# Routing stretch of a fused attention and expert kernel: bf16 warming matmuls, and the gates' one-hots before a split of weights

## The diff under test

The warming after the ranks, in the table of rows, after it and ahead of the expert loop is done by `keep_hot`, a matmul of a bf16 matrix of ones with 256 columns of bf16 numbers, in place of transposes; two of the places are new, and the warming behind the gate matmuls is gone. On VectorE the gates' one-hots stand ahead of `first_lo(8, 10)`.

```diff
-WARM_RANK = 20
-WARM_ROWS = 10
-WARM_SPLIT = 8
+HOT_RANK = 32
+HOT_QUARTER = 4
+HOT_ROWS = 14
+HOT_SPLIT = 8
@@ VectorE
             nc.vector.scalar_tensor_tensor(slot_row[:], TB[:, 0:TCOLS], -1.0, pad[:], ALU.add, ALU.add).then_inc(rows_ready, 1)
-            first_lo(8, 10)
             dve.wait_ge(entry_ready, 1)
             for h in range(0, PAIRS, PAIRS // 2):
                 r = slice(h, h + PAIRS // 2)
                 for part in range(PARTS):
                     last = nc.vector.tensor_tensor(gates1h[:, r, part], tile_is[:, r], by_pair(entry[:, part, :], r, TCOLS), ALU.mult)
                 last.then_inc(gates1h_ready, 1)
+            first_lo(8, 10)
@@ TensorE
-            keep_warm(WARM_RANK)
+            def keep_hot(count):
+                for n in range(count):
+                    mm(bank[7][:, 0:P * PAIR], ones[:], lane_no[:].rearrange("p l s -> p (l s)"), True, True)
+
+            keep_hot(HOT_RANK)
             for n in range(K * TT):
                 r, s = n // PAIR, n % PAIR
                 if n % (PAIR * TABLE_STEP) == 0:
+                    if n:
+                        keep_hot(HOT_QUARTER)
                     pe.wait_ge(onehots, r // TABLE_STEP + 1)
                 ins = mm(TB[:, 0:TCOLS], lanes1h[:, r, :, s], rows1h[:, r, :, s], n == 0, n == K * TT - 1)
             ins.then_inc(table_mm, 1)
+            keep_hot(HOT_ROWS)
             for n in range(K * TT):
...
             ins.then_inc(gates_mm, 1)
-            keep_warm(WARM_ROWS)
@@
             tokens(0)
-            keep_warm(WARM_SPLIT)
+            keep_hot(HOT_SPLIT)
             experts(pe, tile, packed=True, prep=False)
```

## The program it belongs to

```python
t = _to_tokens(x)                      # (8, 256, 256): 2048 tokens
xt = _ln_t(t).reshape(-1, dim)
scores = jnp.einsum('td,ed->te', xt, gate_w)                # 8 experts
probs = jax.nn.softmax(scores, axis=-1)
expert_weights, expert_indices = jax.lax.top_k(probs, 2)
expert_weights = expert_weights / expert_weights.sum(-1, keepdims=True)
x1 = jax.nn.silu(jnp.einsum('ti,eoi->teo', xt, w1))
x3 = jnp.einsum('ti,eoi->teo', xt, w3)
expert_outs = jnp.einsum('teo,eio->tei', x1 * x3, w2)
sel = jnp.take_along_axis(expert_outs, expert_indices[:, :, None], axis=1)
t = t + jnp.einsum('tai,ta->ti', sel, expert_weights).reshape(t.shape)
```

## Baseline

| | |
|---|---|
| median of 3 runs | 500.49 us (499.85 to 500.94) |
| time of the profiled execution | 499.01 us |
| its span in the profile | 497.2 us |
| mean granted TensorE clock | 0.961 |
| TensorE matmuls busy | 453.1 us, 91% of the span |
| VectorE busy | 297.1 us, 60% |
| ScalarE busy | 209.7 us, 42% |
| GpSimd busy | 276.2 us, 56% |

### Its profile

One profiled execution on the slowest core, in us unless ns is written; L12 is line 12 of the kernel. 1 busy time (PEld: TensorE's weight loads), 2 busy tenths in 40 slices (PEclk: granted clock), 3 DMA queues, 4 the chain that ended last, 5 costly groups with the idle time before them and its releaser, 6 DMA issues.

```text
span 497.2 us, 10141 instructions
## 1 busy us (share of the span) xinstructions
PE 453.1 (91%) x2867; PEld 400.4 (81%) x2868; DVE 297.1 (60%) x796; ACT 209.7 (42%) x560; POOL 276.2 (56%) x321
## 2 busy tenths in 40 slices
PE   5997999873899999999999999999999999999990
PEld 4897889863788888888888888888888888888880
DVE  3788999778566376466437643764664376444440
ACT  1244646641155355355425533553554255423320
POOL 7286675401158667757735773687577367723221
PEclk9798999887799999999999999999999999999996
DMA  7801111169056557558515651565575101211210
GB/s 226 313 2 50 60 63 63 65 133 165 21 95 127 109 95 117 117 88 134 115 35 96 117 116 32 95 117 116 92 128 113 34 11 32 32 32 22 32 21 11
DMA packets 81287, 42.75 MB, mean 86 GB/s; under 512 B 60808, under 2 KB 79120, under 8 KB 81008
## 3 DMA queue, kind: packets, MB, share of 16 engines
q1 hardware_dynamic: 73728, 32.64, 30.5%
q0 software_dynamic: 7088, 9.84, 11.6%
q10 hardware_dynamic: 448, 0.01, 0.1%
HBM read 33.30 MB, written 9.18 MB: 85 GB/s over the span
## 4 chain that ended last, share of the span: by engine, by line
PE 77%; DVE 13%; issue 3%; ACT 2%; DMA 2%; POOL 1%; SPq 0%; DVEq 0%; POOLq 0%
PE bank L1049 66%; PE bank L1046 11%; DMA wo_sb<-in_L_conv_Wo_dram 2%; DVE s_col L828 1%; DVE st L738 1%; DVE prob L864 1%; ACT p_col L638 1%; DVE prob L860 1%; ACT p_row L640 1%; DVE s_neg L839 1%; DVE x_sb L846 1%; DVE s_top L838 1%; DVE pT_lo L808 1%; DVE v_lo L877 1%; DVE lanes1h L949 1%
## 5 line engine op out<-in xcount | busy, mean ns | idle before, releaser
L1049 PE MATMUL bank<-w_hi,xgT_hi 128*128 128x512 f32 x288 | 122.6, 426 | 4.2 <-issue 4.1
L1049 PE MATMUL bank<-w_lo,xgT_hi 128*128 128x512 f32 x288 | 114.0, 396 | 0.0
L1049 PE MATMUL bank<-w_hi,xgT_lo 128*128 128x512 f32 x288 | 113.5, 394 | 0.0
L981 DVE TENSOR_TENSOR hid<-bank,gated 128x256 f32<-128x256 f32 x144 | 60.1, 418 | 79.4 <-ACT gated L698 79.3
L698 ACT ACTIVATE gated<-bank 128x256 f32<-128x256 f32 x144 | 55.3, 384 | 114.5 <-PE bank L1049 114.1
L985 DVE TENSOR_TENSOR hT_lo<-bank,hT_hi 128x256 fp32r<-128x256 f32 x144 | 59.8, 415 | 66.9 <-ACT hT_hi L702 66.9
L576 POOL DMA_INDIRECT out_dram<-y_sb,scatter_idx x36 | 58.0, 1612 | 74.4 <-DVE y_sb L992 56.1
L1049 PE MATMUL bank<-w2T_hi,hT_hi 128*128 128x256 f32 x288 | 87.0, 302 | 0.9 <-DVE hT_lo L985 0.9
L702 ACT ACTIVATE hT_hi<-bank 128x256 fp32r<-128x256 f32 x144 | 54.9, 381 | 75.5 <-PE bank L1046 75.5
L391 POOL TENSOR_TENSOR w_lo<-wT,w_hi 128x512 fp32r<-128x512 f32 x56 | 78.4, 1719 | 10.8 <-ACT w_hi L680 10.8
L1049 PE MATMUL bank<-w2T_lo,hT_hi 128*128 128x256 f32 x288 | 81.0, 281 | 0.0
(11 more groups left out here) (213 smaller groups left out, 730.5 us busy)
## 6 DMA issues: line engine op xcount, KB each, us to landing
raw<-in_L_ffn_w_dram SPq DMA_DIRECT2D x84, 256.0 KB, 5.2
raw<-in_L_ffn_w_dram SPq DMA_DIRECT2D x3, 1024.0 KB, 12.6
out_dram<-x_sb SPq DMA_DIRECT2D x8, 256.0 KB, 2.1
normed_tokens<-xn SPq DMA_DIRECT2D x8, 256.0 KB, 2.2
x_sb<-in_x_dram SPq DMA_DIRECT2D x2, 512.0 KB, 7.0
x_sb<-in_x_dram SPq DMA_DIRECT2D x1, 1024.0 KB, 11.2
xg<-normed_tokens,gather_idx POOLq DMA_INDIRECT x36
out_dram<-y_sb,scatter_idx POOLq DMA_INDIRECT x36, 3.9
```

The lines of the kernel that those rows point to most:

```text
L981: nc.vector.tensor_tensor(hid[q % 2][:], UP[q % 2][:, QW:2 * QW], gated[q % 2][:], ALU.mult).then_inc(hid_ready, 1)
L1049: return nc.tensor.matmul(ps, lhsT, rhs, start=start, stop=stop)
```

## Forecast, written ahead of the run

It took waits alternating between VectorE and TensorE to bound the stretch before the TensorE-bound expert loop. Three terms save 3.9 us warm, 1.4 us at half clock; 3.4 us likeliest gives 497.1 us, range 495.8 to 499.4.

## Timing with the edit

New time over old: 0.9919, so faster.

The changed kernel takes 496.56 us (median of 5 runs, 495.8 to 497.0) and the kernel before 500.49 us (5 runs, 499.1 to 502.56). The ratio is 0.9919, with a 95% interval of 0.9898 to 0.994: 3.9 us less, 3.0 to 5.1 by the interval.

A forecast was written before the change was run, and what follows sets the result against it.

The forecast's parts named there:

- Three terms: Path from slots to first tokens: one-hots start at once, gate matmuls warm, ten transposes gone; 3.9 us saved if clock holds.
- the split that no longer stands ahead of the one-hots: VectorE after the slots are known: without the 1.28 us split of weights first, the one-hots start 1.1 us earlier.
- the warm gate matmuls: TensorE before the tokens: if the warm clock holds, the last 16 take 1.25 us, ending at 127.6 instead of 130.7.
- the transposes that are gone: TensorE between gate matmuls and tokens: ten warming transposes, 1.39 us, no longer stand there.
- a cold clock: Clock stays at half: 14 warming matmuls end at 125.2, gate matmuls at 130.2, and 1.4 us is saved.
- the start of the one-hots: VectorE: one-hots start 1.1 us earlier, the first half ready near 124.6 and the second near 126.3.
- the second half of the gate matmuls: TensorE: their one-hots are ready near 126.3; with a warm clock these 16 take 1.25 us, to 127.6.
- The split that was moved back: VectorE, after the one-hots: the split of two units of weights ends at 127.6, before the first expert tile needs it.
- The gather of the first tokens: Ahead of the token transposes: the first gather had finished by about 126, so the tokens don't wait for it.
- The way to a slower kernel: Added matmuls at half clock delay the table; clock falls in first expert tile, costing 2.5 us: 501.6 us; slower 0.04.

## Review

### Why the prediction was right, and where it missed

**The measured cause.** The stretch between the ranking and the expert loop became 4.34 us shorter (21.55 to 17.21 us, counted from the scan that closes the ranking), and the loop behind it kept its 364.10 us. The largest part is the clock: the 32 gate matmuls ran at 2.4 GHz in place of 1.2 GHz. From the first of them to the tokens, whose transposes follow them, it takes 3.03 us, against 4.78 us with the ten warming transposes behind them taken out of the kernel before: 1.75 us. Those ten transposes are 1.22 us (6.00 to 4.78), the order on VectorE (the gates' one-hots ahead of the split of two units of weights) 1.21 us (from the slot row, which ends the table of rows, to the first gate matmul, 3.18 to 1.97), and the table, whose matmuls ran warm, 0.18 us. With 0.02 us lost behind the tokens, that is the 4.34. The warm clock comes from the number and places of the warming operations, not from their kind. These are lengths in one execution of each kernel; by the medians the whole is 3.9 us (500.49 to 496.56).

**Three terms, and none given back.** The prediction took the saving from the split that no longer stands ahead of the one-hots, from the warm gate matmuls, and from the transposes that are gone. All three are in the runs. The order put into the kernel before moved the gate matmuls 1.20 us forward and left them at 4.98 us (ratio 0.9966). Taking the ten transposes alone from the kernel before brought the tokens 1.22 us nearer to the gate matmuls (ratio 0.9982). The new warming with the old order, the ten gone as well, ran the gate matmuls warm and gave 0.9937; its stretch was 18.58 us, against 20.40 with the ten gone and the old warming, and that difference of 1.82 us is the warming by itself. All three intervals lie below 1.

**What it gave no reason for.** The prediction took the warm gate matmuls with the words that they come if the warm clock holds, and priced a cold clock too. It didn't say what would hold the clock. In the profiled execution the clock held all the way. With the split put back and the same instructions up to the slot row it fell within the table and was back before the gate matmuls. So the gate matmuls ran warm in both, once by a way that the prediction hadn't described.

**The size that was off.** The prediction had 3.9 us for a clock that holds and 3.4 us as the likeliest, as part of the gate matmuls might stay slow. None did in the profiled execution, and it saved 4.34 us there. That the medians give the same 3.9 us as the sum is in part luck: runs of the kernel before lay between 499.1 and 502.56 us, and the sum was short of the trace. The term that was sized too small is the start of the one-hots: put at 1.1 us sooner, measured at 1.39 us (counted from the scan, 12.29 to 10.90 us). It left out that the matmuls of the table run faster on a warm clock (0.18 us), and it kept 0.24 us between the starts of the slot row and of the one-hots, where 0.13 us was left. And 0.08 us is a rounding: it counted from 131.6 us for the tokens before, and the timeline has 131.68.

**What binds now.** The prediction let the second half of the gate matmuls wait for its one-hots. So it was: the chain of waits holds all six one-hot operations and 1.48 us of matmuls, where it held three and 4.98 us before. The split that was moved back ended 1.6 us before the first expert matmul and delayed nothing. The gather of the first tokens wasn't waited for either, as predicted: in the kernel after the DMA engines were idle from 128.5 us on and the tokens were transposed from 129.66. That leaves some 1.1 us before it would be.

**The way to a slower kernel.** It had the added matmuls run at half clock and hold up the table, and the clock fall in the first expert tile. The first part occurs once: with the new warming and the old order the clock fell to 0.50 in the table, and four warming matmuls took 1.04 us in place of 0.60. But they held up nothing: the slot row came 10.94 us after the scan, against 10.95 in the kernel before and 10.77 in the changed one, where the table ran warm. The rest doesn't occur: the clock was 1.00 for the first expert matmul in every profile, also with no warming ahead of the gates.

**The name of the change is not its cause.** The changed kernel with all its bf16 warming matmuls put back to transposes, in the same counts and places, took 496.71 us, and 17.22 us for the stretch. The kernel before let TensorE idle 2.9 us ahead of the table and the clock fell there. The changed one shortens that to 1.6 us, fills the gaps of the table, and has fourteen more behind it. With only the 32 warming matmuls behind the ranking kept, and those in and behind the table taken out, the clock fell within the table, the gate matmuls began cold, and the stretch took 18.19 us.

**What stays open.** How often the clock falls in the table of the changed kernel, and how often the gate matmuls run cold in any of these kernels, as one profile shows one execution; why the same instructions up to the slot row left the clock at 1.00 in one profile and at 0.50 in another; and whether the fourteen behind the table would do without the matmuls in its gaps.

### What to carry to other kernels

Look at the granted clock wherever TensorE waits for another engine, and price a burst of matmuls behind such a wait at both levels; here the clock alone was 1.75 us of 4.98. Warming cost nothing here in time that TensorE would wait anyway, just ahead of the real burst, and cost nearly its full length between a burst and what waits behind it (1.22 us for ten transposes). When a change swaps one warming operation for another and moves it too, run the old operation in the new places before crediting the kind.

### What the runs showed of the hardware

- The clock came back after different lengths of the same unbroken run of gate matmuls: 5.0 us in the kernel before, 2.7 us with no warming ahead of the gates; in the kernel before with only the order changed it came back 5.3 us after their start, in the transposes behind them. So 32 matmuls took 4.98 us in three profiles and 3.97 to 3.98 us in two.
- The clock differed where the instructions up to there were the same. The twenty transposes behind the ranking took 2.38 us in the kernel before and 4.32 us in the kernel with only the order changed, where the clock was 0.50. The Trainium skill, "TensorE: Matmul & The Clock Gate", section "What's actually happening", says that the same kernel measures different numbers of cold matmuls from run to run; these two traces agree.
- Transposes of the identity held the clock at 1.00 as bf16 matmuls did, over 32, 4, 4, 4 and 14 of them.
- The clock fell without a long idle time ahead of it. With only the 32 warming matmuls behind the ranking it fell at 122.4 us: TensorE had been idle 1.64 us ahead of the table and had then run 0.40 us of every 1.36. With the new warming and the old order it fell at 121.8 us, though four matmuls stood in each gap and the idle time was 0.53 us; in the changed kernel's own profile it did not fall in that place. With no warming ahead of the gates it fell 1.2 us after the last matmul of the ranking, and the idle time ahead of that ranking had been 1.67 us.
